# Fewer and larger transfers between the stages, with first loads on two queues

## The edit

- The scratch tensors in DRAM get other orders of dimensions (qk, v, y, inverse), so that one DMA covers what four to sixteen covered: a chunk's qk_hi in one store (four before), qk_lo the same, v in one (four before), y of a group and chunk in one (four before), inverse loaded in two for a chunk (sixteen before). The load of v for a group is four DMAs (one before), with runs of 64 elements (68 in att_b) in place of 256 (272).
- Maxima and sums are laid out on every second row of a 32-row square, so the transposed far sums are added without DMAs, and the near sums reach scol in four DMAs.
- In an attention, ScalarE's queue issues the first group's q loads, and the first two groups rely on the padding of qop and omit the row copy qop<-qop.
- In mid and end, ScalarE's queue issues the loads of wp, the first x and the signs; the first product waits for wp alone, and bo, gamma and beta have a semaphore of their own.
- In mid, VectorE waits for the qkv weights and scales them ahead of item X of chunk 1, not ahead of the first item.

```diff
-        STORE = 16 * (8 + NG)
+        STORE = 16 * 3
...
-                sp.wait_ge(hi_ready, M * G + M)
-                sp.wait_ge(lo_ready, M * G + 2 * M)
-                for hl, t in ((0, qk_hi), (1, qk_lo)):
-                    for a in range(2):
-
-                        for qk in range(2):
-                            dst = dram["qk"][b, :, hl, qk, :, c * CH:(c + 1) * CH]
-                            dst = dst.rearrange("(m a) p t -> a p m t", a=2)[a]
-                            sp.dma_start(dst, t[64 * a:64 * a + 64, par, KT * qk:KT * qk + KT, :].bitcast(F32))\
-                              .then_inc(stored[par], 16)
+                for hl, t, ready, n in ((0, qk_hi, hi_ready, M * G + M), (1, qk_lo, lo_ready, M * G + 2 * M)):
+                    sp.wait_ge(ready, n)
+                    dst = dram["qk"][b, hl].rearrange("q (m a) p t -> (a p) (q m) t", a=2)
+                    sp.dma_start(dst[:, :, c * CH:(c + 1) * CH], t[:, par, :, :].bitcast(F32)).then_inc(stored[par], 16)
                 sp.wait_ge(v_kept, G + 2)
-                for gh in range(NG):
-                    sp.dma_start(dram["v"][b, gh, c][:, 0:TB * GH * VW].rearrange("p (t j e) -> p t j e", t=TB, j=GH),
-                                 vt[:, par, :, GH * gh:GH * gh + GH, :]).then_inc(stored[par], 16)
+                sp.dma_start(dram["v"][b, c][:, 0:TB * H * VW].rearrange("p (t h e) -> p t h e", t=TB, h=H),
+                             vt[:, par, :, :, :]).then_inc(stored[par], 16)
...
-        qk_g = dram["qk"].rearrange("b g h q (j d) t -> (b g) h q d j t", d=HD)
-        v_g = dram["v"].rearrange("b g c p e -> (b g) p c e")[:, :, :, 0:TB * GH * VW]
+        qk_g = dram["qk"].rearrange("b h q g (j d) t -> b g h q d j t", d=HD)
+        qk_g = [qk_g[g // NG, g % NG] for g in range(GROUPS)]
+        v_g = [[dram["v"][g // NG, c][:, 0:TB * H * VW].rearrange("p (t g e) -> g p t e", t=TB, g=NG)[g % NG]
+                .rearrange("p t (j e) -> p t j e", j=GH) for c in range(NC)] for g in range(GROUPS)]
...
-                    sp.dma_start(kop[rows, par, :, cols].bitcast(F32), qk_g[g, r % 2, 1, :, :, cols]).then_inc(qk_in[par][c], 16)
-                    sp.dma_start(qop[rows, par, c, :, :].bitcast(F32), qk_g[g, r // 2, 0, :, :, cols]).then_inc(qk_in[par][c], 16)
+                    sp.dma_start(kop[rows, par, :, cols].bitcast(F32), qk_g[g][r % 2, 1, :, :, cols]).then_inc(qk_in[par][c], 16)
+                    if g:
+                        sp.dma_start(qop[rows, par, c, :, :].bitcast(F32), qk_g[g][r // 2, 0, :, :, cols])\
+                          .then_inc(qk_in[par][c], 16)
                 if g < 2:
-                    sp.wait_ge(q_padded[par], c + 1)
-                sp.dma_start(qop[MROW:MROW + 1, par, c, :, :].bitcast(F32),
-                             qop[96:97, par, c, :, :].bitcast(F32)).then_inc(qk_in[par][c], 16)
-                if c == NC - 1:
-                    sp.dma_start(va[:, par, :, :, :].rearrange("p (c t) j e -> p c (t j e)", c=NC), v_g[g])\
-                      .then_inc(v_in[par], 16)
+                    sp.sem_inc(qk_in[par][c], 16)
+                else:
+                    sp.dma_start(qop[MROW:MROW + 1, par, c, :, :].bitcast(F32),
+                                 qop[96:97, par, c, :, :].bitcast(F32)).then_inc(qk_in[par][c], 16)
+                for a in range(NC) if c == NC - 1 else ():
+                    sp.dma_start(va[:, par, TB * a:TB * (a + 1), :, :], v_g[g][a]).then_inc(v_in[par], 16)
 
             for c in range(NC):
                 load(0, c)
+            sp.wait_ge(m_padded, 2)
             for item in PLAN:
...
-                        sp.dma_start(row[:, :, k, :], mrow[SQUARE * k:SQUARE * k + UNITS, c, :].bitcast(F32))\
+                        sp.dma_start(row[:, :, k, :], mrow[SQUARE * k:SQUARE * (k + 1):SPREAD, c, :].bitcast(F32))\
                           .then_inc(m_in[c], 16)
-                if kind == "FT":
-                    c = item[2]
-                    n = FARS.index(c)
-                    sp.wait_ge(f_turned, TURNED[g, c])
-                    if g > 0:
-                        sp.wait_ge(s_ready, done(g - 1, c))
-                    for k in range(P // SQUARE):
-                        row = frow[SQUARE * k:SQUARE * k + UNITS, n, :].rearrange("u (i e) -> u i e", e=PIECE)
-                        for i in range(SQUARE // PIECE):
-                            sp.dma_start(fcol[SQUARE // PIECE * k + i::P // UNITS, n, :], row[:, i, :])\
-                              .then_inc(f_in[n], 16)
                 if kind == "O":
                     c = item[2]
                     sp.wait_ge(o_kept, done(g, c) + 1)
                     if done(g, c) > 2:
                         sp.wait_ge(s_ready, done(g, c) - 2)
-                    for j in range(GH):
-                        h, cols = GH * (g % NG) + j, slice(c * CH, (c + 1) * CH)
-                        sp.dma_start(dram["y"][g // NG, h, :, cols], y[STRIP * j:STRIP * j + HD, c % 2, :])\
-                          .then_inc(y_out[c % 2], 16)
-                        sums = y[STRIP * j + HD:STRIP * j + HD + 1, c % 2, :].rearrange("o (i e) -> o i e", e=PIECE)
-                        sp.dma_start(scol[STRIP * j:STRIP * (j + 1), c % 2, :], sums).then_inc(s_in[c % 2], 16)
+                    sums = y[HD:P:STRIP, c % 2, :].rearrange("j (t k i) -> j k t i", t=TB, k=P // SQUARE)
+                    for k in range(P // SQUARE):
+                        sp.dma_start(scol[SQUARE * k:SQUARE * (k + 1):SPREAD, c % 2, :], sums[:, k, :, :])\
+                          .then_inc(s_in[c % 2], 16)
+                    sp.dma_start(dram["y"][g // NG, g % NG, :, c * CH:(c + 1) * CH], y[:, c % 2, :])\
+                      .then_inc(y_out[c % 2], 16)
                 if kind == "SU":
                     c = item[2]
                     sp.wait_ge(s_ready, done(g, c))
-                    sp.dma_start(dram["inverse"][g // NG, g % NG, c].rearrange("j (i e) -> (j i) e", e=PIECE),
-                                 inverse[:, c % 2, :]).then_inc(s_out[c % 2], 16)
+                    rows = dram["inverse"][g // NG, c, GH * (g % NG):GH * (g % NG) + GH, :]
+                    sp.dma_start(rows.rearrange("j (t k i) -> k (j t) i", t=TB, k=P // SQUARE),
+                                 inverse[0:P:SPREAD, c % 2, :]).then_inc(s_out[c % 2], 16)
...
+            for c in range(NC):
+                for r in range(PAIRS):
+                    act.dma_start(qop[r * HD:(r + 1) * HD, 0, c, :, :].bitcast(F32),
+                                  qk_g[0][r // 2, 0, :, :, c * CH:(c + 1) * CH]).then_inc(qk_in[0][c], 16)
...
-                        dve.wait_ge(f_in[n], F_DMAS * (g + 1))
-                        dve.tensor_tensor(scol[:, c % 2, :], scol[:, c % 2, :], fcol[:, n, :], ALU.add).then_inc(s_summed, 1)
+                        dve.wait_ge(f_turned, TURNED[g, c])
+                        dve.tensor_tensor(scol[:, c % 2, :], scol[:, c % 2, :], frow[:, n, :], ALU.add).then_inc(s_summed, 1)
...
-                sp.dma_start(y[:, G % 2, :, :], dram["y"][b].rearrange("(k h) d t -> (h d) k t", k=KT)[:, :, cols])\
-                  .then_inc(y_in[G % 2], 16)
-                for h in range(H):
-                    part = slice(HD * (h % (H // KT)), HD * (h % (H // KT) + 1))
-                    sp.dma_start(inverse[part, G % 2, h // (H // KT), :],
-                                 dram["inverse"][b, h // GH, c, h % GH:h % GH + 1, :].to_broadcast([HD, CH])).then_inc(y_in[G % 2], 16)
+                rows = dram["y"][b].rearrange("g (j s) t -> (g j) s t", s=STRIP)
+                for k in range(KT):
+                    heads = slice(k * H // KT, (k + 1) * H // KT)
+                    sp.dma_start(y[:, G % 2, k, :], rows[heads, 0:HD, cols]).then_inc(y_in[G % 2], 16)
+                    sp.dma_start(inverse[:, G % 2, k, :],
+                                 dram["inverse"][b, c, heads, :].unsqueeze(1).to_broadcast([H // KT, HD, CH]))\
+                      .then_inc(y_in[G % 2], 16)
...
             load_y(0)
-            sp.dma_start(wp[:, :, :], w.rearrange("(t p) n -> p t n", p=P)).then_inc(w_in, 16)
-            load_x(0)
             if norm:
                 for t, src in zip((bo, gamma, beta), norm):
-                    sp.dma_start(t[:, :], row_of(src).to_broadcast([P, D])).then_inc(w_in, 16)
-            sp.dma_start(w1s[:, :, :].bitcast(F32), dram["w1s"]).then_inc(signs_in, 16)
-            sp.dma_start(w2s[:, :, :].bitcast(F32), dram["w2s"]).then_inc(signs_in, 16)
+                    sp.dma_start(t[:, :], row_of(src).to_broadcast([P, D])).then_inc(norm_in, 16)
             load_y(1)
             load_x(1)
...
-                    sp.wait_ge(qk_hi_ready, M * (G + 1))
-                    sp.wait_ge(qk_lo_ready, M * (G + 1))
-                    for hl, t in ((0, qk_hi), (1, qk_lo)):
-                        for a in range(2):
-                            for qk in range(2):
```

(76 more changed lines are left out.)

## What the kernel has to compute

```python
x = x + attn_a(layernorm(x))   # causal softmax, then times a decay matrix of width 512, then @ v, @ W_proj
x = x + ffn(layernorm(x))      # weights replaced by alpha * sign(w), exact gelu, 256 -> 1024 -> 256
x = x + attn_b(layernorm(x))   # biases, causal softmax, @ Wo + bo, layernorm with gamma and beta
x = x + ffn(layernorm(x))      # the same weights again
```

```python
att = jnp.where(causal, q @ k.T * (1.0 / math.sqrt(hd)), -jnp.inf)
att = jax.nn.softmax(att, axis=-1)
att = att * decay_weight_matrix(T)      # in attn_a alone
y = att @ v
```

## Where the time went without the edit

| what | value |
|---|---|
| span of the profiled execution (its own time) | 2714.6 us (2716.31 us) |
| TensorE busy | 2399.4 us, 88% |
| VectorE busy | 1956.2 us, 72% |
| ScalarE, GpSimd busy | 1497.6 us, 1054.6 us |
| DMA queue q1 | 177.81 MB, 185712 packets |
| packets under 512 B | 90352 of 185947 |
| issue to landing, att_a kop, qop loads (128 KB, median) | 6.4, 7.0 us |
| issue to landing, qk stores of qkv_a (256 KB, median) | 4.8, 4.5 us |
| issue to landing, y loads of mid (512 KB, median) | 3.7 us |
| issue to landing, sign weights of mid (1 MB each) | 7.2, 9.1 us |
| issue to landing, att_a va loads (512 KB, median) | 12.3 us |
| issue to landing, beta of end (128 KB) | 6.4 us |
| first att_a load issued; second att_a chunk's first matmul | 157.43 us; 178.41 us |

### Profiler output for the unedited kernel

One profiled execution on the slowest core, in us unless ns is written; L12 is line 12 of the kernel. 1 busy time (PEld: TensorE's weight loads), 2 busy tenths in 40 slices (PEclk: granted clock), 3 DMA queues, 4 the chain that ended last, 5 costly groups with the idle time before them and its releaser, 6 DMA issues. The chain is left out here.

```text
span 2714.6 us, 44575 instructions
## 1 busy us (share of the span) xinstructions
PE 2399.4 (88%) x13600; PEld 1368.4 (50%) x13600; DVE 1956.2 (72%) x4832; ACT 1497.6 (55%) x3293; POOL 1054.6 (39%) x1274
## 2 busy tenths in 40 slices
PE   4959999999999999749996699999999999993788
PEld 2535545555554555337764355555555555542666
DVE  5568888878887877337663787878788787842887
ACT  1218687776867767514331166666666666671233
POOL 0037877788787778713211301010000101003552
PEclk8969999999999999969998699999999999996999
DMA  4995142342514230055546742351523425004210
GB/s 129 254 144 70 22 61 40 45 53 30 78 26 56 40 45 6 8 151 116 118 96 127 92 63 39 44 68 28 66 35 49 62 30 69 8 5 136 70 55 32
DMA packets 185947, 180.66 MB, mean 67 GB/s; under 512 B 90352, under 2 KB 122864, under 8 KB 184944
## 3 DMA queue, kind: packets, MB, share of 16 engines
q1 hardware_dynamic: 185712, 177.81, 37.6%
HBM read 114.37 MB, written 61.60 MB: 65 GB/s over the span
## 5 line engine op out<-in xcount | busy, mean ns | idle before, releaser
L703 POOL TENSOR_TENSOR att_a_wd<-att_a_wt,decay 128x256 f32<-128x256 f32 (+3 forms) x896 | 754.7, 876 | 212.8 <-PE att_a_po L874 122.4
L729 ACT ACTIVATE att_b_wt<-att_b_ps 128x512 f32<-128x512 f32 (+3 forms) x1280 | 591.8, 538 | 347.6 <-PE att_b_ps L852 345.5
L769 DVE TENSOR_REDUCE att_a_mpart<-att_a_pm 128x1 f32<-128x512 f32 x768 | 508.6, 685 | 117.1 <-PE att_a_pm L839 112.5
L769 DVE TENSOR_REDUCE att_b_mpart<-att_b_pm 128x1 f32<-128x512 f32 x768 | 502.6, 684 | 96.2 <-PE att_b_pm L839 94.7
L839 PE MATMUL att_a_pm<-att_a_kop,att_a_qop 128*128 128x512 f32 (+3 forms) x1280 | 511.9, 425 | 54.2 <-DMA att_a_qop<-att_a_qop 28.9
L729 ACT ACTIVATE att_a_wt<-att_a_ps 128x512 f32<-128x512 f32 (+3 forms) x896 | 432.4, 510 | 210.7 <-PE att_a_ps L855 148.0
L839 PE MATMUL att_b_pm<-att_b_kop,att_b_qop 128*128 128x512 f32 (+3 forms) x1280 | 487.7, 399 | 49.8 <-DMA att_b_qop<-att_b_qop 30.6
L852 PE MATMUL att_b_ps<-att_b_qop,att_b_kop 128*128 128x512 f32 (+3 forms) x1280 | 455.3, 385 | 13.0 <-DMA att_b_qop<-att_b_mrow 8.2
L713 POOL TENSOR_SCALAR_AFFINE_SELECT att_b_wt<-att_b_wt 128x512 f32<-128x512 f32 x128 | 81.6, 637 | 851.0 <-ACT att_b_wt L729 851.0
L839 PEld LDWEIGHTS att_a_pm<-att_a_kop,att_a_qop 128*128 128x128 f32 x1280 | 238.8, 194 | 317.4 <-DVE att_a_mpart L769 140.3
L839 PEld LDWEIGHTS att_b_pm<-att_b_kop,att_b_qop 128*128 128x128 f32 x1280 | 245.0, 194 | 267.8 <-DVE att_b_mpart L769 131.4
(11 more groups left out here) (165 smaller groups left out, 2500.6 us busy)
## 6 DMA issues: line engine op xcount, KB each, us to landing
att_a_kop<-qk SPq DMA_DIRECT2D x128, 128.0 KB, 6.4
att_a_qop<-qk SPq DMA_DIRECT2D x128, 128.0 KB, 7.0
att_b_kop<-qk SPq DMA_DIRECT2D x128, 128.0 KB, 6.3
att_b_qop<-qk SPq DMA_DIRECT2D x128, 128.0 KB, 6.7
qk<-qkv_a_qk_hi SPq DMA_DIRECT2D x32, 256.0 KB, 4.8
qk<-qkv_a_qk_lo SPq DMA_DIRECT2D x32, 256.0 KB, 4.5
qk<-mid_qk_hi SPq DMA_DIRECT2D x32, 256.0 KB, 4.2
qk<-mid_qk_lo SPq DMA_DIRECT2D x32, 256.0 KB, 4.6
```

The lines of the kernel that those rows point to most:

```text
L703: pool.tensor_tensor(wd[:, kq % 2, j, a:z], wt[:, kq % buffers, j, a:z], keep["decay"][:, u:u + z - a], ALU.mult).then_inc(w_decayed, 1)
L729: act.activation(wt[:, kq % buffers, j, a:CH], pe_[:, n % EBANKS, 0:CH - a], ACT.Exp)\
L769: dve.tensor_reduce(mpart[:, c, piece, u:u + 1], pm[:, n % MBANKS, 0:w], AX.X, ALU.max, negate=True).then_inc(m_reduced, 1)
```

## Timing with the edit

Run time went down by 1.7%.

The changed kernel took 2675.06 us (median of four, 2671.95 to 2678.44), against 2720.65 us before (median of four, 2717.49 to 2722.33): a ratio of 0.9834, 95% interval 0.9817 to 0.9851, so 1.7% faster and clear of the noise. Its profiled execution has a span of 2670.2 us.

The account below looks back on a forecast made before the run. TensorE sets the pace inside stages (2399.4 us busy of 2714.6), so only the seams where it stands still count: 18 + 8 + 6 + 3 + 6 + 4 = 45 us less. Predicted 2675 us, range 2660 to 2695.

Parts of the forecast that it names:

- Mid's start: Before mid's first product: without VectorE's wait for the last bias, yt starts near 1164.5 in place of 1183.22, 18 us less.
- a landing of 5 to 8 us, with the signs sharing the engines: At mid's start: after four issues of about 0.45 us, the loads land in 5 to 8 us, putting yt near 1164.5.
- End's start: Before end's first product: TensorE waits for y and inverse, four issues, no longer for beta behind 21 issues; 8 us less.
- The tails of the projections: Ends of qkv_a and mid: one v store for four; 6 us less in the first, limited by landing, and 3 in mid.
- The starts of the attentions: At each attention's start: row copy gone, q and k issued in parallel, but the transfers themselves bind; 3 us less, twice.
- The tails of the attentions: At each attention's end: four sum copies instead of eight alternating issues; 2 us less, twice.
- Inside the attentions, nothing: Between the first and last products of att_a and att_b: the change gains no time.
- The way to the other side: In the attentions: v's 256 B pieces and large y stores hold TensorE 3.5 us in 16 groups, 2732 us; slower 0.02.

## Afterwards

### Why the prediction came out right in total and wrong in its steps

The changed kernel took 2675.06 us and the forecast was 2675; but that is a sum of misses that cancel. The time came from five places, by the matched matmuls of the two traces: 11.9 us ahead of att_a's first product, 11.4 us ahead of mid's, 10.4 us ahead of att_b's, 12.2 us inside att_b and 2.3 us inside att_a; 3.8 us were lost again, in mid (1.1), ahead of end's first product (1.2) and in end (1.5). The main cause is that TensorE stands still for less time at the three seams, 33.7 of the 44.4 us, for two reasons that were tested. Ahead of mid, VectorE no longer waits for the next projection's weights: with that wait moved alone, in the kernel before, the seam fell from 38.9 to 20.3 us, of which 5.2 us went again inside mid, and the kernel took 2697.86 against 2715.59 us. Ahead of the attentions, the stores of the projections leave and land sooner in three pieces a chunk: with twelve put back, att_a began 5.3 us later and the seam before att_b took 5.3 us more, and the kernel 2684.97 us; with only the eight for q and k put back it was 5.1 and 4.2 us. The rest of these two seams was not tested part by part. The other large gain, inside att_b, is that of the sum copies, told below.

- Mid's start, 18 us forecast. Right in mechanism (the wait for the last bias held it), and for that part alone right in size: moved alone, yt came 9.2 us after the stage's first load and the first product 18.6 us sooner. In the whole change it was 10.1 us from first load to first product (29.3 to 19.2 us). The step that failed is "a landing of 5 to 8 us, with the signs sharing the engines": yt could begin only 17.9 us after the first load. With the signs issued behind y, yt came 13.0 us after the first load in end, and with every other load held back 9.4 us.
- End's start, 8 us forecast: the step failed in sign. From first load to first product it took 19.4 us, 16.3 before. TensorE no longer waits for beta, as forecast, but y and inverse came later: the second queue and the fewer issues let the other loads go out beside y and take their share of the engines. Before, 17 issues of 0.46 us had kept them away, and yt was ready after 9.4 us; with the other loads held back in the changed kernel it was 9.4 us again.
- The tails of the projections, 6 and 3 us forecast. Undersized: from v kept to the next stage's first load it was 12.3 us before and 4.5 us after in qkv_a (7.8 less), and 14.7 us and 5.3 us in mid (9.4 less). For qkv_a the landing had been put at 5 to 8 us; the last v store landed 3.5 us after its issue. At mid's end I had seen only the four v issues; the eight stores for q and k in front of them, 0.6 to 1.2 us of the queue each, held v back as well, and put back alone they cost 5.1 and 4.2 us at the two seams. During these stores the engines moved 226 GB/s with twelve a chunk and 332 GB/s with three, so the slower transfer has a part in it that was not measured apart.
- The starts of the attentions, 3 us each: 1.8 and 1.0 us from first load to first product. That the transfers themselves bind was right: DMA shares of 0.98 and 0.96, 118 and 130 GB/s.
- The tails of the attentions, 2 us each: about right, 9.6 to 8.3 us from att_a's last product to the next stage's first load and 9.4 to 7.6 us from att_b's. With each y store cut in four and put ahead of a sum copy as before, they were 9.7 and 9.4 us again.
- "Inside the attentions, nothing": wrong by 12.2 us in att_b. At each boundary between groups VectorE, which keeps one order of work, stood at the reciprocals until the last sum copy had landed, and TensorE ran out of banks. Sums first in the queue and in 128 B rows lowered VectorE's waits from 40.7 to 23.6 us. With the old order alone the interior was 2.5 us longer than in the changed kernel, with the old form of the copies alone 0.9 us (no more than it strays), with both 9.1 us. TensorE's waits for VectorE were 3.8, 3.0 and 6.3 us longer, and with both its granted clock stood at the half level for 13.6 us in place of 6.8 us, each fall near a wait of TensorE: that goes with the surplus of the two together, though up to half of it may be stray, as one trace with the new sums had 10.2 us. The other 3.1 us stay open; 2 of them lie in the first group, where the row copies went. The 2.3 us inside att_a are within what that stretch strays.

The way to the other side that the forecast named, v read in small pieces and large y stores holding TensorE in every group, did not occur: no group of att_b was slower, though SyncE's queue spent 17.75 us on issuing the first four v loads of att_a. The row copies of the maxima waited behind them, and through att_a's first 400 products TensorE was at most 0.5 us later than before, counted from the first.

### What to carry to other kernels

Count a DMA queue as an engine: here an issue took 0.3 to 0.7 us of it, whatever the size (0.36 us for 1 MB), and 1.0 us or more behind stores or loads that kept the DMA engines full; what stands behind it at a stage's end is on the critical path. So look at the rate of the transfers too before calling it issue time. When issues get fewer, ask what follows the first load sooner and shares its engines, and order loads by the time of need, not by what is free to issue them: with the sign weights issued behind y in place of beside it, the first products of mid and end came 4.3 and 5.0 us sooner, and the kernel took 2665.63 us. An engine off the critical path that keeps a fixed order can stop the critical one at a small DMA: look for its waits at the boundaries of groups and for the granted clock behind them, and test the causes together, since two that cost 3.4 us apart cost 9.1 us joined.

### What was not expected of the hardware

- Four stores of 256 KB from 64 partitions each held SyncE's queue for 3.10 us and the next four for 4.07 us, one store of 1 MB from 128 partitions for 0.36 us. The DMA engines were about as busy (0.91 and 0.85) and moved 226 GB/s with the small stores, 332 GB/s with the large ones.
- Two queues moved little more than one at the attention's start, 130 against 118 GB/s with the engines full both times; y and inverse alone moved 114 GB/s with the engines a third busy, and 255 GB/s flowed when other loads ran beside them. The form of the DMAs differed each time, but no run varied it alone.
- Four v loads of 128 KB in pieces of 256 B blocked the issuing queue for 17.75 us while the engines were full; one v load of 512 KB before, at the same point, had taken 0.58 us of it.
